# A 16-batch graph-attention and transformer kernel: where its late weights are requested, when the second layer's preparation runs, where batch 0 keeps its query and key parts, and the order of its first rounds

**Profiler page.** One profiled execution on the slowest core, in us unless ns is written; L12 is line 12 of the kernel. 1 busy time (PEld: TensorE's weight loads), 2 busy tenths in 40 slices (PEclk: granted clock), 3 DMA queues, 4 the chain that ended last, 5 costly groups with the idle time before them and its releaser, 6 DMA issues.

```text
span 789.3 us, 13453 instructions
## 1 busy us (share of the span) xinstructions
PE 733.3 (93%) x4261; PEld 451.9 (57%) x4261; DVE 654.7 (83%) x1555; ACT 657.1 (83%) x1155; POOL 465.7 (59%) x646
## 2 busy tenths in 40 slices
PE   4878799999999999999999999999999999999951
PEld 2655655666575756657575757565575656554220
DVE  3656579898999999999999999979988999878732
ACT  2355588789989898989989898998989899999952
POOL 8444335454747566664747476555756476678565
PEclk9999999999999999999999999999999999999975
DMA  7000303220303021030303021110301220032000
GB/s 253 16 2 14 108 1 94 60 62 4 105 15 107 16 64 58 22 88 28 94 15 107 15 84 39 51 44 15 108 15 42 69 77 18 15 94 76 21 13 27
DMA packets 36631, 42.54 MB, mean 54 GB/s; under 512 B 4160, under 2 KB 29888, under 8 KB 36288
## 3 DMA queue, kind: packets, MB, share of 16 engines
q1 hardware_dynamic: 35552, 40.65, 17.3%
q10 hardware_dynamic: 992, 0.86, 0.4%
HBM read 12.13 MB, written 4.19 MB: 21 GB/s over the span
## 4 chain that ended last, share of the span: by engine, by line
PE 82%; DVE 6%; ACT 3%; POOL 3%; issue 2%; DMA 2%; SPq 0%; DVEq 0%; ACTq 0%; POOLq 0%
PE oacc L2753 14%; PE side L2609 14%; PE sc L2732 13%; PE side L2538 10%; PE side L2664 7%; PE side L2586 6%; PE side L2627 3%; PE side L2688 3%; PE side L2576 3%; PE sc L2730 3%; PE side L2640 2%; PE side L2784 2%; PE side L2776 2%; DVE probs L1956 2%; PE side L2696 1%
## 5 line engine op out<-in xcount | busy, mean ns | idle before, releaser
L1956 DVE TENSOR_TENSOR probs<-sc,neg_heads 128x1024 f32<-128x1024 f32 x207 | 247.5, 1213 | 12.0 <-PE sc L2732 9.1
L1049 ACT ACTIVATE probs<-probs 128x1024 f32<-128x1024 f32 x207 | 214.5, 1055 | 3.0 <-DVE probs L1956 1.9
L2732 PE MATMUL sc<-Qs,Ks 99*128 99x512 bf16 x512 | 157.4, 380 | 1.0 <-ACT probs L1049 0.9
L2753 PE MATMUL oacc<-probs,v 128*32 128x512 f32 x1024 | 125.2, 599 | 0.0
L2609 PE MATMUL side<-h,att 128*128 128x257 f32 x512 | 121.4, 382 | 0.8 <-ACT low L982 0.8
L2609 PEld LDWEIGHTS side<-h,att 128*128 128x128 f32 x512 | 94.9, 190 | 26.1 <-issue 8.3
L572 POOL TENSOR_TENSOR pos<-pos,neg 128x512 f32<-128x512 f32 x32 | 41.5, 1300 | 83.1 <-ACT neg L957 82.8
L610 POOL TENSOR_TENSOR low<-low,neg_T 128x1024 f32<-128x1024 f32 x32 | 67.8, 2138 | 24.5 <-DVE low L1826 24.5
L2732 PEld LDWEIGHTS sc<-Qs,Ks 99*128 99x128 bf16 x512 | 47.2, 98 | 61.0 <-issue 20.8
L620 POOL TENSOR_SCALAR var<-mv 128x4 f32<-128x4 f32 x64 | 15.1, 235 | 108.5 <-DVE mv L1932 107.3
L1083 ACT ACTIVATE y1n<-attn,offset,rstd 128x128 f32<-128x128 f32 x128 | 54.7, 487 | 24.6 <-POOL offset L631 24.6
(11 more groups left out here) (152 smaller groups left out, 1476.2 us busy)
## 6 DMA issues: line engine op xcount, KB each, us to landing
Qs<-att SPq DMA_DIRECT2D x96, 128.0 KB, 2.4
Ks<-att SPq DMA_DIRECT2D x96, 128.0 KB, 2.4
xT<-in_x_cols_dram SPq DMA_DIRECT2D x16, 256.0 KB, 2.7
x_nat<-in_x_dram SPq DMA_DIRECT2D x16, 256.0 KB, 2.9
out_dram<-y1n SPq DMA_DIRECT2D x16, 256.0 KB, 2.0
probs<-in_adj_rows_dram SPq DMA_DIRECT2D x1, 1024.0 KB, 8.8
probs<-in_adj_cols_dram SPq DMA_DIRECT2D x1, 1024.0 KB, 11.3
probs<-in_attention_rows_dram SPq DMA_DIRECT2D x1, 384.0 KB, 4.8
```

The source lines that it names most:

```text
L1049: nc.scalar.activation(probs[:, unit % 2, s, :, :], src, ACT.Exp, scale=SCALE).then_inc(S["probs_ready"][p], 1)
L1956: nc.vector.tensor_tensor(probs[:, unit % 2, s, :, :], sc[k % 2][:, :, :], neg_heads[:, 2 * jp:2 * jp + 2, :], ALU.add).then_inc(S["masked ...
L2732: last = nc.tensor.matmul(sc[k % 2][:, i, :], Ks[p][:, g * GH + s, j * P:(j + 1) * P], Qs[p][:, g * GH + s, :], start=on_vector(b, k), sto ...
L2753: last = nc.tensor.matmul(oacc[s * STRIP:(s + 1) * STRIP, :], v[p][:, 2 * jp + i, g, s, :], probs[:, unit % 2, s, i, :], start=(jp == 0 an ...
```

**Starting point.**

| | before |
|---|---|
| median of three runs | 791.29 us |
| profiled execution | 791.13 us |
| its span | 789.3 us |
| PE busy | 733.3 us (93%), 4261 matmuls |
| VectorE busy | 654.7 us (83%) |
| ScalarE busy | 657.1 us (83%) |
| GpSimd busy | 465.7 us (59%) |

**Task.**

```python
def _gat(inp, adj_mask, W, a):
    h = jnp.matmul(inp, W)
    f1 = jnp.matmul(h, a[:F_, 0]); f2 = jnp.matmul(h, a[F_:, 0])
    e = jax.nn.leaky_relu(f1[:, :, None] + f2[:, None, :], ALPHA)
    if adj_mask is not None:
        e = jnp.where(adj_mask[None, :, :] > 0, e, NEG_INF)
    att = jax.nn.softmax(e, axis=2)
    return jax.nn.elu(jnp.einsum('bij,bjf->bif', att, h))
...
# L0: 128 -> 256 -> 128 features
out = relu(x @ mlp1_w + mlp1_b); residual = out
out = elu(_gat(relu(out), None, W_fc, a_fc)) + residual
out = relu(out @ mlp2_w + mlp2_b); residual = out
out = relu(elu(_gat(relu(out), adj, W_hand, a_hand)) + residual)
...
# L1: q, k, v = split(x @ w_qkv); H = 8 heads of D = 16
scores = jnp.einsum('fnhd,fmhd->fhnm', q, k) / sqrt(D)
scores = jnp.where(mask, scores, -1e9)
t = einsum('fhnm,fmhd->fnhd', softmax(scores), v).reshape(F, N, C)
x = _layernorm(x + t, ln1_g, ln1_b)
f_out = relu(x @ w1 + b1) @ w2 + b2
x = _layernorm(x + f_out, ln2_g, ln2_b)
...
x = _layernorm(x + L0(x, adj)); x = _layernorm(x + L1(x, adj))
```

**Patch.** The change touches the beginning of the kernel. (1) All six late weights are requested by SP, one after the other; before, SP requested three and ScalarE three, after ScalarE had waited for the first weights. (2) VectorE's `prepare_hand`, which waits for all late weights, stands behind `weights1(at[0], ...)` instead of ahead of `local_max1(at[0])`. (3) Batch 0's query and key parts lie in a part of the score buffer `probs`, so that batch 2's attention weights wait for `gat2_made` of batch 0 and no longer for its stacking DMAs. (4) The opening lists of all engines cover eight rounds instead of six, in a new order, with other PSUM banks (`SIDE_AT`) and other masked tiles in batches 0 and 1. The closing lists start one round earlier, and the entries added to them are the repeated round written out; behind them nothing differs.

```diff
 MASKED_AT = {
-    0: (1, 2, 3, 4, 5, 6, 9, 10, 11, 12, 13, 14), 9: ...
+    0: (0, 1, 3, 5, 6, 8, 9, 10, 11, 12, 13, 14), 1: (0, 1, 2, 3, 4, 5, 6, 8, 10, 11, 12, 13, 14),
...
-FIRST_ROUND, LAST_ROUND = 6, 13
+FIRST_ROUND, LAST_ROUND = 8, 12
...
+        def parts(b):
+            return first_parts if opening(b) else qk_parts[b[1]]
...
+        first_parts = (probs[:, 1, 0:2, :, :].rearrange("p a b n -> p (a b) n")[:, 0:3, :].bitcast(BF16)
+                       .rearrange("p s (i n) -> p i s n", i=2))
...
-        weights = [(W2[:, :, :], mlp2_w...), (Wh[:, 2:2 + C], W_hand),
-                   (Wqkv[:, :], w_qkv), (M1[:, :], w1), (M2[:, :], w2),
-                   (rows_b[:, :], rows...)]
+        weights = [(rows_b[:, :], rows...),
+                   (Wh[:, 2:2 + C], W_hand), (W2[:, :, :], mlp2_w...),
+                   (Wqkv[:, :], w_qkv), (M1[:, :], w1), (M2[:, :], w2)]
...
             load_xT((0, 1, True))
-            for dst, src in weights[0::2]:
+            for dst, src in weights:
                 sp.dma_start(dst, src).then_inc(w_loaded, 16)
...
             act.dma_start(cols[:, :], columns).then_inc(cols_loaded, 16)
-            act.wait_ge(first_loaded, W_FIRST)
-            for dst, src in weights[1::2]:
-                act.dma_start(dst, src).then_inc(w_loaded, 16)
             act.wait_ge(dve_const_set, 2)
...
                 if j == 0:
                     if has_former(a):
-                        dve.wait_ge(S["stacked"][p], count("stacked", former(a), 16 * 2 * len(Q_TERMS)))
+                        if opening(former(a)):
+                            dve.wait_ge(S["gat2_made"][p], count("gat2_made", former(a), 2))
+                        else:
+                            dve.wait_ge(S["stacked"][p], count("stacked", former(a), 16 * 2 * len(Q_TERMS)))
                 nc.vector.tensor_scalar(att[p][:, j, :], side("R_rows", a)[:, :],
...
             def opening_rounds():                      # VectorE
-                prepare_hand(at[0])
                 local_max1(at[0])
                 arguments1(at[0])
                 clamp1(at[0])
@@
                 weights1(at[0], 3)
+                prepare_hand(at[0])
                 normalise1(at[0], 0)
...
             def opening_rounds():                      # TensorE, the stretch around load_range
-                released("out1_ready", at[3], 2, 2)
-                project1(at[3], 0)
-                bound_products(at[0], 4)
-                load_range(at[0])
-                row_scores(at[0], ())
-                released("arg2_ready", at[1], 4, 4)
-                rows_of_factors1(at[2])
...
-                scores(at[0], 0)
-                scores(at[0], 1)
-                released("pos2_ready", at[1], 4, 2)
-                attend1(at[2], 0, 0)
...
+                hidden1(at[3], 1)
+                bound_products(at[0], 4)
...
+                attend1(at[2], 0, 0)
+                attend1(at[2], 0, 1)
+                released("low2_ready", at[1], 4, 4)
+                attend1(at[2], 1, 0)
+                attend1(at[2], 1, 1)
+                released("arg2_ready", at[1], 4, 4)
+                attend1(at[2], 3, 0)
+                released("pos1_ready", at[2], 4, 1)
+                attend1(at[2], 2, 0)
+                load_range(at[0])
+                attend1(at[2], 2, 1)
+                attend1(at[2], 3, 1)
...
+                transpose_out2(at[1])
+                row_scores(at[0], ())
+                scores(at[0], 0)
+                scores(at[0], 1)
```

More of the change, by code:

```diff
@@ L1021, in high_part @@
                 act.wait_ge(S[("q_made", "k_made")[i]][p], count(("q_made", "k_made")[i], a))
-                nc.scalar.copy(qk_parts[p][:, i, 0, :], side("qk"[i], a)[:, :]
+                nc.scalar.copy(parts(a)[:, i, 0, :], side("qk"[i], a)[:, :]
                                ).then_inc(S["high_ready"][p], 1)
@@ L2254, in closing_rounds @@
             def closing_rounds():
+                rest(at[9], 0)
+                middle_part(at[9], 0)
+                rest(at[9], 1)
+                mask_scores(at[8], 9)
+                middle_part(at[9], 1)
+                mask_scores(at[8], 10)
+                neighbour_max(at[10], 0)
+                clamp1(at[11])
+                neighbour_max(at[10], 1)
+                mask_scores(at[8], 11)
+                mask_scores(at[8], 12)
+                mask_scores(at[8], 13)
+                mask_scores(at[8], 14)
+                arguments2(at[10], 0)
+                arguments2(at[10], 1)
+                arguments2(at[10], 2)
+                arguments2(at[10], 3)
+                weights1(at[11], 0)
+                weights1(at[11], 1)
+                weights1(at[11], 2)
+                weights1(at[11], 3)
+                statistics(at[6], 3)
+                row_maxima(at[9])
+                residual2(at[7])
+                statistics(at[7], 2)
+                normalise1(at[11], 0)
+                mask_scores(at[9], 0)
+                normalise1(at[11], 1)
+                mask_scores(at[9], 1)
+                normalise2(at[10], 0)
+                mask_scores(at[9], 2)
+                normalise2(at[10], 1)
+                mask_scores(at[9], 3)
+                finish_gat2(at[10], 0)
+                normalise1(at[11], 2)
+                finish_gat2(at[10], 1)
+                finish_gat2(at[10], 2)
+                normalise1(at[11], 3)
+                statistics(at[10], 0)
+                mask_scores(at[9], 4)
+                local_max1(at[12])
+                normalise_heads(at[8], 0)
+                normalise_heads(at[8], 1)
+                mask_scores(at[9], 5)
+                mask_scores(at[9], 6)
+                residual0(at[11], 0)
+                residual0(at[11], 1)
+                statistics(at[8], 1)
+                arguments1(at[12])
+                mask_scores(at[9], 8)
                 rest(at[10], 0)
@@ new lines, in opening_rounds @@
+                rows_of_f2(at[2])
+                released("h1_copied", at[3], 4, 3)
+                project1(at[3], 3)
+                released("out1_ready", at[4], 2, 1)
+                hidden1(at[4], 1)
+                scores(at[0], 4)
+                scores(at[0], 5)
+                attend_heads(at[0], 0, 0)
+                released("h1_copied", at[3], 4, 4)
+                transpose_x1(at[1])
+                scores(at[0], 6)
+                released("out1_ready", at[4], 2, 2)
+                rows_of_f1(at[3])
@@ new lines, in opening_rounds @@
+                project1(at[5], 0)
+                released("res1_ready", at[4], 2, 2)
+                hidden2(at[4], 0)
+                hidden2(at[4], 1)
+                scores(at[2], 5)
+                released("h1_copied", at[5], 4, 1)
+                project1(at[5], 1)
+                released("attn_ready", at[1], 2, 2)
+                project2(at[4], 0)
+                released("out2_ready", at[4], 1, 1)
+                project2(at[4], 1)
+                released("h1_copied", at[5], 4, 2)
@@ new lines, in opening_rounds @@
+                rows_of_terms2(at[4], 0)
+                released("rest_ready", at[3], 2, 1)
+                rows_of_terms2(at[4], 1)
+                attend_heads(at[2], 1, 0)
+                attend_heads(at[2], 1, 1)
+                scores(at[2], 10)
+                scores(at[2], 11)
+                released("rest_ready", at[3], 2, 2)
+                transpose_y1(at[1])
+                released("low2_ready", at[4], 4, 4)
+                project_v(at[3])
+                scores(at[2], 12)
@@ new lines, in opening_rounds @@
+                released("y1T_copied", at[1], 1, 1)
+                hidden1(at[6], 0)
+                released("arg2_ready", at[4], 4, 4)
+                feed_hidden(at[1])
+                released("v_copied", at[3], 1, 1)
+                hidden1(at[6], 1)
+                scores(at[2], 13)
+                released("hid_ready", at[1], 1, 1)
+                feed_out(at[1])
+                released("out1_ready", at[6], 2, 1)
+                project1(at[6], 0)
+                scores(at[2], 14)
@@ new lines, in opening_rounds @@
+                row_scores(at[3], ((at[2], 14), (at[2], 15),))
+                attend2(at[4], 1, 1)
+                scores(at[3], 0)
+                released("pos2_ready", at[4], 4, 2)
+                attend1(at[5], 0, 0)
+                attend1(at[5], 0, 1)
+                released("att1_ready", at[5], 4, 4)
+                attend1(at[5], 1, 0)
+                released("pos2_ready", at[4], 4, 4)
+                transpose_out2(at[4])
+                attend1(at[5], 1, 1)
+                scores(at[3], 1)
@@ new lines, in opening_rounds @@
+                released("pos1_ready", at[5], 4, 1)
+                attend1(at[5], 2, 0)
+                scores(at[3], 2)
+                attend1(at[5], 2, 1)
+                released("pos1_ready", at[5], 4, 2)
+                attend1(at[5], 3, 0)
+                released("sum2_ready", at[4], 1, 1)
```

(226 more changed lines are left out.)

1221 lines of the change are left out of this document (783 added, 438 removed), and 49 rows, old and new, of tables (MASKED_AT, SIDE_AT).

**Effect.** Change in run time: -0.68%.

The changed kernel takes 786.16 us (median of four runs, 785.77 to 787.08) against 791.34 us before: a ratio of 0.9932, 95% interval 0.9915 to 0.9950, so 5.2 us are saved, between 4.0 and 6.7. Measured again later, beside fresh runs of the kernel before, it was 0.9939 (0.9919 to 0.9960). The profiled execution took 786.25 us, its span is 784.3 us, 5.0 us less than before.

A forecast was written before the change was run, and what follows sets the result against it. The prediction took TensorE to bound the kernel, with the opening's savings passing to the end: 3 us (preparation) + 5 us (pauses) - 0.4 us (added mask matmuls) = 7.6 us, so about 783.7 us, between 778 and 789.5 us.

The forecast's parts named there:

- TensorE bounds the kernel, and what the opening saves passes to the end: Whole kernel: TensorE hardly pauses from 120 us on (39.75 us busy of 40), so the opening's savings reach the end.
- The new order fills 5 of the 12.4 us of pauses: Between 40 and 100 us: batch 2's first-layer attention and the new order fill TensorE's pauses, saving 5 of 12.4 us.
- The moved preparation takes away 3 us, and the requests from one queue cost little: Before 20 us: nearly all of TensorE's 3.1 us wait goes, saving 3 us; later weights cost little, given slack.
- The strongest way to the other side: Late preparation and batch 0's scores delay VectorE and ScalarE; pauses move to 100 to 160 us; time 792.5 us.

**Why the prediction was right on the side and too large in the size.**

Measured against the kernel before, the change saves 5.2 us (791.34 to 786.16 us, ratio 0.9932, interval 0.9915 to 0.9950); the forecast was 7.6 us, to 783.7 us with a range of 778 to 789.5.

**The main cause.** The gain comes from the new order of the opening, with batch 0's query and key parts in the score buffer. With the requests of the late weights and the place of the second layer's preparation put back as they were, the kernel still took 0.9946 of the time before, 4.3 us less, where the whole change gave 4.8 us beside the same runs of the kernel before. TensorE's pauses between 40 and 100 us fell from 12.4 to 5.4 us, and to 5.9 us with that part of the change alone; in the three kernels that kept the old order they stayed at 11.5 to 11.7 us. From 120 us on TensorE is as full as it was, so the saving stays. One place shows how. Before, TensorE stood still for 2.45 us at 85 us, where the range of the scores is read; VectorE made batch 2's factors (`fac`) only behind that reading, and its attention weights (`att`) from 88.17 us on:

```profile
84.78 0.27 PE L2563 MATMUL oacc<-ident,probs 128*128 128x128 f32 x1
87.50 0.62 PE L2538 MATMUL side<-ident,fac 128*128 128x128 f32 x4 [2.45 <-DVE fac L1776]
88.17 0.81 DVE L1787 TENSOR_SCALAR att<-side,fac 128x512 f32<-128x512 f32 x1 [0.81 <-PE side L2538]
```

After, batch 2's attention weights are made from 75.70 us on, and its first-layer attention fills the place:

```profile
75.70 2.97 DVE L2056 TENSOR_SCALAR att<-side,fac 128x512 f32<-128x512 f32 x4 [1.02 <-PE side L2956]
84.89 5.47 PE L3027 MATMUL side<-h,att 128*128 128x257 f32 x24 [0.78 <-ACT low L1068]
```

How much of the 4.3 us is the order, and how much the masked tiles and the parts in the score buffer, was not tried apart; the order needs these parts, as VectorE's list now makes batch 2's attention weights ahead of batch 0's parts.

**"TensorE bounds the kernel, and what the opening saves passes to the end."** Right. The pauses of the first 120 us fell by 7.2 us and the span by 5.0 us. Of the difference 1.95 us is that TensorE was busy for longer, and 0.2 us pauses behind 120 us.

**"The new order fills 5 of the 12.4 us of pauses."** Right in kind, and close in size: 7.0 us of these pauses went, and 4.3 us reached the end with that part of the change alone. The new order also lengthens the pauses between 20 and 40 us, which the forecast left out: they are 2.2 us in the kernel before, 4.0 us in the changed kernel and 4.7 us with the order alone, but 2.4 to 3.0 us in the kernels that kept the old order.

**"The moved preparation takes away 3 us, and the requests from one queue cost little."** This is the step that failed. On top of the new order the two together gave about half a microsecond (0.9939 against 0.9946, within the noise), where the sum had 3 us. Three things were wrong in it.

The first is what TensorE waited for. The forecast put its wait of 3.1 us for the local maximum down to the late weights alone. In the kernel before, the preparation's last copy ended at 18.26 us, with GpSimd's fill of `Ks`:

```profile
14.67 3.51 POOL L534 MEMSET Ks<- 3x4096 bf16 x1
16.76 1.50 DVE L1747 COPY probs<-probs 128x128 f32<-128x128 f32 x1
18.29 0.16 DVE L1756 TENSOR_REDUCE local<-h 128x1 f32<-128x4 f32 x1
```

With the order alone changed, the weights had landed 1.6 us earlier, and the copy, now begun at 15.15 us, still ended at 18.26 us. Most of the 1.5 us that the forecast took for the copy's own length was a hold: begun at 14.50 us it took 0.23 us. With the preparation out of the way the same fill holds the next step, the clamp of the factors, to 18.2 us. So TensorE's factor products start at 18.35 us at the earliest, instead of 20.59 us: 2.2 us are to be had and not 3. Only with that fill moved did they start at 16.20 us.

The second is the direction of the requests. The preparation could begin at 12.05 and 12.46 us in the two profiles with one queue, against 14.72 and 13.11 us in the two with the requests shared: the weights came earlier, not later. Begun at 12.05 or 12.46 us, the preparation is over by 14.7 us, just as the fill begins. In the kernel before, the requests alone gave 0.9958 (3.3 us), and the moved preparation alone 0.9965 (2.8 us); with both, and without the new order, it was 0.9980. The two are remedies for one wait and don't add. That the second does harm beside the first in the old order is not shown, since these intervals overlap.

The third is the slack. The moved preparation left time in which VectorE was idle (12.4 to 14.7 us) and now stands on the chain, between the first layer's attention weights and its first normalisation (22.4 to 26.1 us). There GpSimd's mask instruction runs beside it, and its first product takes 1.24 us instead of 0.29 and its last copy 0.79 instead of 0.23 us. The changed kernel with the preparation put back ahead of the first layer gave 0.9900, 7.9 us, which is 2.7 to 3.1 us more than the change as made; the two gains, 4.3 us of the order and 3.3 us of the requests, nearly add up to that.

**The rest of the shortfall: the clock.** The forecast had no term for it. TensorE's granted clock fell to 0.51 between 35 and 40 us and to 0.55 between 75 and 80 us, that is to the lower level of 1.2 GHz, each time after pauses (1.72 us at 34 us and 2.22 us at 71.5 us were the longest). A second profile of the changed kernel shows the same (0.59 and 0.50); the kernel before has 1.00 in both stretches. Four matmuls that had taken 1.96 us before took 3.43 us, and TensorE's busy time rose by 1.95 us in all, of which the two added matmuls for one more tile masked by TensorE are 0.4 us. With twelve idle matmuls in those pauses the clock stayed at 1.00 there and the kernel took 784.32 us instead of 786.69 us, 2.4 us less.

A pause alone does not decide it: with the preparation put back, and with the fill moved, TensorE paused at the same place for 1.73 and 1.72 us, and the clock stayed at 1.00 between 35 and 40 us. What made the difference is not shown. But the clock is a large part of what separates the changed kernel from the one with the preparation put back. There TensorE begins the stretch from 35 us on 1.04 us earlier (34.69 against 35.73 us), takes 2.14 us instead of 3.43 us for the four matmuls, and is at batch 0's next factors 3.5 us earlier (38.57 against 42.08 us). So the two losses, that of the moved preparation and that of the clock, overlap and must not be added.

The Trainium skill (TensorE: Matmul & The Clock Gate, Part 1) says that a gate halves TensorE's clock by how busy it has lately been; by that rule filler work pays, and this case's runs agree (0.9910 against 0.9939).

**The strongest way to the other side**, that the late preparation and the shared score buffer hold the engines up and the pauses move to 100 to 160 us, did not come about: TensorE was busy for 20.00 of 20 us between 100 and 120 us and for 40.00 of 40 us behind that. Its first half was true, the preparation did hold VectorE up, but within 20 to 40 us.

The time fell well inside the range, which spans 11.5 us, because the larger term, the order, was nearly right. The size of the other term was not.

**What to carry to other kernels.**

When an engine waits for a late step, ask what that step waits for before moving it: sooner data may let it run in idle time, while a step moved "behind" something can land on the chain, and two remedies for one wait don't add. In a stretch where TensorE pauses, count the clock as well as the pause: matmuls right after it took up to 1.8 times as long here, and work without a use in the pause can pay. When another engine's clear or mask instruction overlaps a small VectorE operation on the chain, look at that operation's duration against its usual one (2.24 against 0.16 us here): the profile counts the hold as busy time.

**What the runs showed of the hardware that I had not expected.**

- A VectorE tensor_scalar of 128x4 with its operands in SBUF, usually 0.16 us, took 2.24 us while GpSimd filled a buffer, and ended at 18.22 us, within 0.03 us of the fill's end (18.19). With the fill moved it took 0.17 us. The 128x512 tensor_scalars that read PSUM took 0.80 to 0.81 us each in the opening, those beside GpSimd's mask instruction as well as the others. A copy held by the fill ended at 18.26 us in two kernels, whether it began at 16.76 or at 15.15 us. The Trainium skill (SBUF — State Buffer, SBUF: two separate sides) says that VectorE's two-port operations and GpSimd share a pair of ports by an exclusive lock, so that the later one waits for the whole of the other; by that rule the clamp waits for the fill's end, and the trace agrees.
- A tensor_tensor with both inputs in SBUF was held only until 4.67 us after the start of GpSimd's 7.12 us mask instruction, in both of the kernels shown (4.66 to 4.67 us in all six profiles with the moved preparation), and the next ones ran in their usual 0.29 us with 2.4 us of it still to go; a copy was held to its end (26.14 against 26.06 us). The Trainium skill (SBUF — State Buffer, SBUF: two separate sides) would have the product, which has two inputs in SBUF, wait for the whole of a GpSimd instruction that reads SBUF; the measurement differs, and why is open.
- Six weight transfers asked for one after the other by one queue had landed by 12.05 and 12.46 us in two profiles, and by 14.72 and 13.11 us in two where two queues shared the requests. The last of them, 64 KB, took 7.33 us from request to landing in the kernel before, and the two of its kind take a median of 3.3 us after. What made the difference, the one queue or the new order of the six, was not tried apart.
- Twelve idle matmuls made the kernel 2.4 us faster, 784.32 instead of 786.69 us.
